# Vision-transformer tower on one core: groups of 6, 10, 10 and 6 images in tiles of any 128 tokens, with the work of the first and the last step in a new order

## The chip, the cores and the metric

The kernel runs on one core of a Trainium2 chip. The metric is the time of one execution on the device in microseconds (us); the time of a kernel is the median of its runs.

## The reference

32 images of 3 x 96 x 96 are cut into 36 patches each; with a class token an image has 37 tokens, so 1,184 tokens of 256 channels in all. What is computed, in order:

```
h = concat(class_token, patches @ W_lin.T + b_lin) + position_embeddings       # 32 x 37 x 256
X = layernorm(h)
V = X @ Wv;  K = exp(X @ Wk);  Q = sigmoid(X @ Wq)
S = cumsum(K * V, over tokens) / (cumsum(K, over tokens) + 1e-6)
h = h + (S * Q) @ Wc
X = layernorm(h)
up = quant(X) @ ternary(w1).T                    # 256 -> 1024, per-token 8-bit scale
y  = silu(depthwise_conv_3_taps(up, along tokens) + conv_b)
h  = h + quant(y) @ ternary(w2).T                # 1024 -> 256
```

`quant` scales each token by its largest magnitude and rounds to 8 bits; `ternary` divides a weight matrix by its mean magnitude, rounds and clips to -1, 0, 1. Cumulative sums and convolution run within one image.

## The kernel before

The order of work is written out by hand: each engine has its own instruction list, and semaphores tie them. The images go through in four groups, `SIZES = [8, 9, 9, 6]` (L39). A group is cut into tiles of at most three whole images, 111 tokens (`TI`, L36, L44): 3, 3, 3 and 2 tiles. Work on single tokens (embedding, layer norms, quantizing, hidden layer out and in) goes tile by tile with tokens on partitions; work along tokens (the sums of the attention, the convolution) goes for a whole group at once with channels on partitions. Many instructions therefore cost once per tile, whatever its tokens, and others grow with the group.

After a start (weights and x loaded, x and W_lin transposed, `embed` of group 0 and part of group 1) the list has four steps g = 0 to 3 and a tail. In step g the attention of group g is computed, the first half of the feed-forward layer (up, convolution) of group f = g - 1, the second half (silu, quantize, down) of group e = g - 2, and the embedding of group g + 1. PE's order is at L626 to L691, ACT's at L842 to L902, DVE's at L1135 to L1205, POOL's at L412 to L441. I call a step's start the start of its first instruction on PE, `project(g, "v")`.

PSUM is four pairs of banks, used in a ring (L77 to L84): `take(key)` on PE waits until the use four places earlier has been emptied by ACT or DVE. So a tile that is slow to be read holds up the use that comes four places later.

What the change and the argument touch:

- x comes in two halves of 16 images. `transpose_x` (PE, L472) and `collect_x` (ACT, L712; for the first half DVE's `collect_second_bank` takes the second bank) bring them to channel order. The second half is regrouped by POOL (L357), and step 0 transposes and copies all six chunks of it in a row, since group 1 (images 8 to 16) needs image 16.
- The positions plus bias, `pos_sb`, are loaded by ACT's queue three times over (L696 to L701) to fill 111 rows; POOL adds bias and positions (L339) and DVE adds the sum to each embedded tile (L928).
- `keep_busy` (L453) is filler on PE with no use but its activity. Twelve such matmuls stand ahead of chunks 4 and 5 of the first half.
- Per group, DVE runs `key_values`, `running_sums`, two `keys_reciprocal`, `running_mean`; POOL computes `gate` between them; `attn_out` (PE) needs the mean.
- `token_scales(f)` on DVE needs POOL's `centre(f)` and the root after it; POOL does `add_last_tap` of an earlier group ahead of `centre`. `scale_tokens`, `tokens_to_channels`, `collect_tokens`, `ffn_up`, `collect_up`, `hidden_to_channels`, `conv_middle`, `conv_sides` follow in that order for group f; `hidden_to_tokens`, `silu`, `hidden_max`, `hidden_scales`, `round_hidden`, `rounded_to_channels`, `collect_rounded`, `ffn_down`, `scale_down`, `add_residual` for group e.
- In the tail, group 2 (9 images) still has its second half to do and group 3 (6 images) its whole feed-forward layer. ACT rounds group 2's tiles there (`round_tile`, L894 to L896), between the parts of group 3's convolution.

## Time and profile before

| | us |
|---|---|
| median of 3 runs | 194.5 (193.25 to 196.14) |
| the profiled execution | 193.43 |
| its span, first to last instruction | 191.6 |
| PE busy in the span | 146.3 (76%) |
| DVE busy | 126.1 (66%) |
| ACT busy | 100.4 (52%) |
| POOL busy | 57.4 (30%) |
| mean granted TensorE clock | 0.893 of full |

Busy time counts computing instructions of each engine. PE and PEld are matmuls and weight loads on TensorE, DVE is VectorE, POOL is GpSimd. The averages hide that the stages have different limits: PE is busy in nearly all of step 1 and for little more than half of the tail.

### The profile page before, as it was taken

What the parts mean: (1) busy time and instruction counts of PE and PEld (TensorE: products, weight loads), DVE (VectorE), ACT (ScalarE), POOL (GpSimd) and SP (SyncE); (2) the same over time, 40 slices, a digit from 0 to 9 for tenths busy, and PEclk for the clock granted to TensorE, in tenths of its full rate; (3) what the DMA queues carried; (4) which work ended last, traced back from release to release, by engine and by line L of the source; (5) the groups of instructions that cost most, each with busy time, mean ns of one, the idle gap of its engine ahead of it and who ended that gap; (6) DMA issues with size and microseconds to landing.
All of it is one profiled execution on the core that took longest, in us unless ns stands there. A gap on an engine that the chain in (4) does not pass through costs nothing. (4 is left out here: it accounts for less than half of the span.)

```text
span 191.6 us, 2556 instructions
## 1 busy us (share of the span) xinstructions
PE 146.3 (76%) x894; PEld 116.7 (61%) x894; DVE 126.1 (66%) x254; ACT 100.4 (52%) x144; POOL 57.4 (30%) x76
## 2 busy tenths in 40 slices
PE   7897998965969999969994998946852893149274
PEld 5786786754746787648772878933632882139163
DVE  0173566999682991997999485779669426680622
ACT  0655311694314138755924877395780764593730
POOL 5010124933351330644093323806403310000400
PEclk9999999997888999999998599996999698556957
DMA  5999960000000000000000000110000010000011
GB/s 189 274 306 404 260 178 3 0 3 2 0 0 0 3 0 2 0 0 3 0 2 0 0 0 5 31 32 0 3 0 0 24 48 0 2 0 3 22 50 48
DMA packets 4568, 9.09 MB, mean 47 GB/s; under 512 B 910, under 2 KB 3340, under 8 KB 4428
## 3 DMA queue, kind: packets, MB, share of 16 engines
q1 hardware_dynamic: 4256, 8.70, 15.4%
q10 hardware_dynamic: 300, 0.23, 0.6%
q8 instruction: 7, 0.11, 0.2%
q14 instruction: 5, 0.04, 0.1%
HBM read 7.71 MB, written 1.21 MB: 47 GB/s over the span
## 5 line engine op out<-in xcount | busy, mean ns | idle before, releaser
L493 PE MATMUL pair<-linT,xT 128*111 128x256 f32 (+1 forms) x132 | 31.8, 397 | 4.0 <-ACT xT L720 3.6
L493 PEld LDWEIGHTS pair<-linT,xT 128*111 128x111 f32 (+1 forms) x132 | 23.5, 181 | 10.6 <-ACT xT L717 4.4
L757 ACT ACTIVATE y<-pair,cb_sb,cw_sb 128x333 f32<-128x333 f32 (+1 forms) x24 | 13.2, 623 | 9.4 <-PE pair L556 9.4
L545 PE MATMUL pair<-w1T,xqT 128*111 128x512 f16 (+1 forms) x44 | 12.7, 442 | 5.8 <-ACT xqT L834 3.4
L595 PE MATMUL pair<-w2T,q2T 128*111 128x256 f16 (+1 forms) x88 | 15.2, 350 | 1.3 <-ACT q2T L824 1.3
L1009 DVE SCALAR_TENSOR_TENSOR y<-pair,cw_sb,y 128x324 f32<-128x324 f32 (+1 forms) x24 | 11.9, 537 | 6.5 <-ACT y L757 3.8
L962 DVE RECIPROCAL krec<-ksum 128x333 f32<-128x333 f32 (+2 forms) x8 | 15.7, 1982 | 0.0
L556 PE MATMUL pair<-ident,up 111*128 111x111 f32 (+1 forms) x88 | 11.9, 286 | 4.8 <-DVE y L1018 3.5
L787 ACT ACTIVATE up<-pair,step 111x1024 f32<-111x1024 f32 (+1 forms) x10 | 10.7, 1113 | 9.3 <-PE pair L545 9.3
L409 POOL TENSOR_TENSOR o_sb<-o_sb,h 111x256 f32<-111x256 f32 (+1 forms) x9 | 6.3, 723 | 30.3 <-ACT o_sb L798 30.3
L595 PEld LDWEIGHTS pair<-w2T,q2T 128*111 128x111 f16 (+1 forms) x88 | 14.2, 175 | 1.7 <-issue 1.7
L556 PEld LDWEIGHTS pair<-ident,up 111*128 111x128 f32 (+1 forms) x88 | 10.3, 158 | 7.2 <-DVE y L1018 3.9
L581 PE MATMUL pair<-ident_h,act 111*128 111x111 f16 (+1 forms) x72 | 6.3, 259 | 9.5 <-ACT act L814 7.6
L511 PE MATMUL pair<-hnT,wk_sb 128*128 128x333 f32 (+2 forms) x32 | 10.6, 483 | 3.6 <-ACT hnT L725 3.6
L545 PEld LDWEIGHTS pair<-w1T,xqT 128*111 128x111 f16 (+1 forms) x44 | 6.1, 147 | 10.7 <-ACT xqT L834 3.7
L521 PE MATMUL pair<-wc_sb,x_flat 128*111 128x256 f32 (+1 forms) x44 | 10.7, 387 | 2.2 <-DVE y L1018 1.8
L343 POOL TENSOR_TENSOR rstd<-var,minus_half 111x1 f32<-111x1 f32 x6 | 5.3, 884 | 21.8 <-DVE var L1125 21.8
L581 PEld LDWEIGHTS pair<-ident_h,act 111*128 111x128 f16 (+1 forms) x72 | 5.4, 126 | 10.4 <-issue 6.8
L928 DVE TENSOR_TENSOR h<-pair,pos_sb 111x256 f32<-111x256 f32 (+1 forms) x11 | 4.4, 400 | 10.3 <-PE pair L493 10.2
L1026 DVE TENSOR_REDUCE amax<-act 111x1 f32<-111x1024 f32 (+1 forms) x9 | 10.4, 1211 | 1.1 <-ACT act L777 1.1
L511 PEld LDWEIGHTS pair<-hnT,wk_sb 128*128 128x128 f32 x32 | 6.6, 217 | 6.4 <-issue 2.4
L717 ACT COPY xT<-pair 128x288 f32<-128x288 f32 x12 | 8.0, 717 | 4.7 <-PE pair L482 4.7
(125 smaller groups left out, 317.4 us busy)
## 6 DMA issues: line engine op xcount, KB each, us to landing
x_flat<-in_x_dram SPq DMA_DIRECT2D x6, 576.0 KB, 12.9
up<-in_L_ffn_w_dram SPq DMA_DIRECT2D x1, 1024.0 KB, 12.5
act<-in_L_ffn_w_dram SPq DMA_DIRECT2D x1, 1024.0 KB, 17.0
out_dram<-o_sb SPq DMA_DIRECT2D x10, 96.0 KB, 1.7
lin_sb<-in_L_tok_W_lin_dram SPq DMA_DIRECT2D x1, 768.0 KB, 5.0
wk_sb<-in_L_attn_Wk_dram SPq DMA_DIRECT2D x1, 256.0 KB, 10.3
wv_sb<-in_L_attn_Wv_dram SPq DMA_DIRECT2D x1, 256.0 KB, 10.4
wq_sb<-in_L_attn_Wq_dram SPq DMA_DIRECT2D x1, 256.0 KB, 10.8
```

Of the source, the lines that this page charges most:

```text
L493: last = nc.tensor.matmul(ps[:n, j % 2, :D], xT[:, k, FIRST[g] * L + t0:FIRST[g] * L + t0 + n], linT[:, k, :], start=(k == 0), stop=(k == ...
L511: last = nc.tensor.matmul(ps[:, e, :T[g]], w_sb[:, d, e * P:(e + 1) * P], hnT(g)[:, d, :], start=(d == 0), stop=(d == KD - 1))
L521: last = nc.tensor.matmul(ps[:n, j % 2, :D], o_t(g)[:, d, t0:t0 + n], wc_sb[:, d, :], start=(d == 0), stop=(d == KD - 1))
L545: last = nc.tensor.matmul(ps[:n, b, :], xqT(f)[:, d, t0:t0 + n], w1T[:, d, b * BANK:(b + 1) * BANK], start=(d == 0), stop=(d == KD - 1))
L556: last = nc.tensor.transpose(ps[:, b, t0:t0 + n], up_t[:n, j, c0:c0 + P], ident[:n, :n])
L581: last = nc.tensor.transpose(ps[:, k * P:k * P + n], q2_of[f][:n, j, k * P:(k + 1) * P], ident_h[:n, :n])
L595: last = nc.tensor.matmul(ps[:n, j % 2, :D], q2T[:, j, k, :n], w2T[:, k, :], start=(k == 0), stop=(k == KH - 1))
L757: nc.scalar.activation(y_of[f][:, k, :], pair(("f1", f, i))[:, b, :T[f]], ACT.Identity, bias=cb_sb[:, k:k + 1], scale=cw_sb[:, k, 1:2]).th ...
L787: nc.scalar.activation(up_t[:n, j, :], ps[:n, :, :].rearrange("p b c -> p (b c)"), ACT.Copy, scale=step1[:n, j:j + 1]).then_inc(up_ok, 1)
L962: nc.vector.reciprocal(krec(g)[:, d, :], ksum(g)[:, d, :]).then_inc(krec_ok, 1)
L1009: last = nc.vector.scalar_tensor_tensor(yv[:, k, :, 1:], v[:, :, :L - 1], cw_sb[:, k, 0:1], yv[:, k, :, 1:], ALU.mult, ALU.add)
L1026: nc.vector.tensor_reduce(amax2[:n, j:j + 1], act_of[f][:n, j, :], AX.X, ALU.max, apply_absolute_value=True).then_inc(am2_ok, 1)
```

## The change

Groups are 6, 10, 10 and 6 images, and a tile is any 128 tokens of its group, which need not be whole images: 2, 3, 3 and 2 tiles (128 + 94, 128 + 128 + 114 tokens). Groups 0 and 1 now are exactly the first half of x. Since a tile can begin within an image, its positions are a rotated copy of the 37 rows: `pos_sb` is loaded once with 37 rows, and three matmuls with a selection matrix `pick` (built on POOL) make `pos_t`, which ACT copies out. These matmuls stand between chunks 3 and 4 of x ahead of the filler. The second half of x is transposed and copied in two parts, three chunks ahead of group 0's `attn_out` and three after group 1's keys. The order of the last step and of the tail is new on PE, ACT, DVE and POOL.

```diff
-    SIZES = [8, 9, 9, 6]
+    SIZES = [6, 10, 10, 6]
-    TILES = [[(i * L, min(TI, n - i) * L) for i in range(0, n, TI)] for n in SIZES]
+    TILES = [[(t0, min(P, t - t0)) for t0 in range(0, t, P)] for t in T]
-    R = TI * L
+    R = P
...
-    ring = [("lin", 0), ("lin", 1)] + [("x", 0, k) for k in range(KF)]
+    ring = [("lin", 0), ("lin", 1)] + [("x", 0, k) for k in range(4)] + [("pos",)] + [("x", 0, k) for k in range(4, KF)]
...
# POOL
+            nc.gpsimd.tensor_copy(pick[:, :].rearrange("p (i l) -> p i l", l=L),
+                                  ident[:L, :L].unsqueeze(1).to_broadcast([L, pick.shape[1] // L, L])).then_inc(pick_ok, 1)
...
-            for j in range(NT[1] - 1):
-                inv_root_tile(1, j)
+            inv_root_tile(1, 0)
             regroup(1)
+            inv_root_tile(1, 1)
...
             add_residual(G - 3)
+            round_hidden(G - 2)
             add_residual(G - 2)
# PE
+            def spread_positions():
+                ps = take(("pos",))
+                pe.wait_ge(pick_ok, 1)
+                pe.wait_ge(pos_ok, 1)
+                for j in range(NTM):
+                    at = j // 2 * D
+                    last = nc.tensor.matmul(ps[:, j % 2, at:at + D], pick[:, j * P:(j + 1) * P], pos_sb[:, :],
+                                            start=True, stop=True)
+                last.then_inc(pos_ps, 1)
...
-            transpose_x(0)
+            transpose_x(0, 0, 4)
+            spread_positions()
+            transpose_x(0, 4, KF)
...
             embed(1, 0)
             weight_sum()
-            embed(1, 1)
...
-                if e >= 0:
+                if e >= 0 and g < G - 1:
                     for j in range(NT[e]):
                         hidden_to_tokens(e, j)
                 project(g, "q", wq_sb, q_ps)
...
                     tokens_to_channels(f)
+                if g == G - 1:
+                    for j in range(NT[e]):
+                        hidden_to_tokens(e, j)
...
                 if g == 0:
-                    transpose_x(1)
+                    embed(1, 1)
                 if g + 1 < G and NT[g + 1] > 2:
                     embed(g + 1, 2)
+                if g == 0:
+                    transpose_x(1, 0, KF // 2)
+                    pe.wait_ge(wc_in, 16)
+                if g == G - 1:
+                    attn_out(g)
...
-                attn_out(g)
+                if g < G - 1:
+                    attn_out(g)
...
-                if e >= 0:
+                if e >= 0 and g < G - 1:
                     ffn_down(e)
                 if g + 1 < G:
                     to_channels(g + 1, "hnT", hn, hn_ok, hnT_ps)
                     project(g + 1, "k", wk_sb, k_ps)
+                if g == 0:
+                    transpose_x(1, KF // 2, KF)
+                    transpose_up_weights()
             tokens_to_channels(G - 1)
             for j in range(NT[G - 1]):
                 ffn_up(G - 1, j)
+            ffn_down(G - 3, 0, 2)
+            hidden_to_channels(G - 1, 0)
+            hidden_to_channels(G - 1, 1)
+            ffn_down(G - 3, 2)
             for j in range(NT[G - 2]):
                 hidden_to_tokens(G - 2, j)
-            for i in range(KH // 2):
+            for i in range(2, KH // 2):
                 hidden_to_channels(G - 1, i)
# ACT
-            for i in range(TI):
-                act.dma_start(pos_sb[i * L + 1:(i + 1) * L, :], pos[0, 1:, :]).then_inc(pos_in, 16)
...
+            act.dma_start(pos_sb[:, :], pos[0, :, :]).then_inc(pos_in, 16)
+            act.dma_start(add_sb[1:L, :], b_lin.unsqueeze(0).to_broadcast([L - 1, D])).then_inc(bias_in, 16)
+            act.dma_start(add_sb[0:1, :], cls[0, 0:1, :]).then_inc(cls_in, 16)
...
-            collect_x(0)
+            collect_x(0, 0, 4)
+            act.wait_ge(pos_ps, 1)
+            nc.scalar.copy(pos_t[:, 0:2, :], pair(("pos",))[:, :, :D])
+            nc.scalar.copy(pos_t[:, 2, :], pair(("pos",))[:, 0, D:2 * D]).then_inc(pos_t_ok, 1)
+            collect_x(0, 4, KF)
...
                 if g == 0:
-                    collect_x(1)
+                    collect_x(1, 0, KF // 2)
+                    keys(1)
+                    collect_x(1, KF // 2, KF)
                     act.wait_ge(w1T_ps, 1)
...
                     collect_tokens(f)
+                if g == G - 1:
+                    silu(e)
...
             scale_tokens(G - 1)
-            scale_down(G - 3)
             collect_tokens(G - 1)
             collect_up(G - 1, 0)
+            scale_down(G - 3, 0, 2)
+            conv_middle(G - 1, 0)
+            conv_middle(G - 1, 1)
+            scale_down(G - 3, 2)
             silu(G - 2)
-            for i in range(KH // 2):
-                conv_middle(G - 1, i)
-                if i < NT[G - 2]:
-                    round_tile(G - 2, i)
+            conv_middle(G - 1, 2)
+            conv_middle(G - 1, 3)
# DVE
-            tile_moments(1, 1)
             tile_normalise(1, 0)
-            tile_normalise(1, 1)
...
+                if 0 < g < G - 1:
+                    embed_add(g + 1, 0)
                 keys_reciprocal(g, 0)
                 if 0 < g < G - 1:
-                    embed_add(g + 1, 0)
+                    embed_add(g + 1, 1)
+                if g == 0:
+                    tile_moments(1, 1)
                 keys_reciprocal(g, 1)
-                if 0 < g < G - 1:
-                    embed_add(g + 1, 1)
+                if g == 0:
+                    tile_normalise(1, 1)
...
                     residual(g)
+                    second_moments(g)
                     if f >= 0:
                         conv_sides(f, 3)
-                    second_moments(g)
-
+                if g == G - 2:
+                    token_scales(g)
+            for j in range(NT[G - 3]):
+                hidden_max(G - 3, j)
+            hidden_scales(G - 3)
             residual(G - 1)
             second_moments(G - 1)
-            conv_sides(G - 2, 2)
+            conv_sides(G - 2, 0)
             token_scales(G - 1)
-            conv_sides(G - 2, 3)
+            for i in range(1, KH // 2):
+                conv_sides(G - 2, i)
             collect_up_last()
             conv_sides(G - 1, 0)
+            conv_sides(G - 1, 1)
             for j in range(NT[G - 2]):
                 hidden_max(G - 2, j)
             hidden_scales(G - 2)
-            for i in range(1, KH // 2):
-                conv_sides(G - 1, i)
+            conv_sides(G - 1, 2)
+            conv_sides(G - 1, 3)
```

## Rows read from the trace of the kernel before

**Rows 1.** Windows: start:end, length, busy us (instructions) by engine, PEclk, DMA share, GB/s

```profile
13.30:28.70 15.40, 14.29 (x80) 11.22 (x79) 8.50 (x28) 5.61 (x7) 2.40 (x4) 1.00 0.95 290
...
30.00:59.70 29.70, 23.22 (x122) 17.45 (x121) 25.02 (x42) 12.94 (x18) 15.27 (x12) 0.89 0.00 1
59.70:86.40 26.70, 24.37 (x137) 18.33 (x136) 19.20 (x41) 15.01 (x24) 8.60 (x9) 1.00 0.00 1
86.40:120.00 33.60, 29.60 (x179) 24.01 (x178) 26.55 (x52) 21.83 (x33) 12.95 (x15) 0.90 0.01 1
120.00:152.20 32.20, 21.21 (x139) 17.17 (x138) 25.43 (x52) 20.20 (x29) 11.65 (x16) 0.89 0.04 10
152.20:191.60 39.40, 20.90 (x151) 18.24 (x149) 17.02 (x32) 19.81 (x27) 3.53 (x5) 0.74 0.09 24
```

**Rows 2.** The chain that ended last, merged: start, length, engine, tile, line

```profile
148.24 4.30 PE pair L595 x24
...
161.39 3.39 DVE amax L1026 x3
```

**Rows 3.** Timeline of the start: start, length, engine, line, operation, idle before

```profile
12.78 1.48 PE L456 MATMUL pair<-busy 128*128 128x256 bf16 x12
13.31 0.73 POOL L339 TENSOR_TENSOR pos_sb<-pos_sb,add_sb 111x256 f32<-111x256 f32 x1 [10.03 <-DMA add_sb<-in_L_tok_b_lin_dram]
...
14.91 1.21 PE L482 MATMUL pair<-ident,x_r 96*128 96x96 f32 x12 [0.66 <-DVE x_r L909]
...
17.01 10.58 PE L493 MATMUL pair<-linT,xT 128*111 128x256 f32 x48 [0.45 <-DVE xT L919]
```

**Rows 4.** DMA queues of the page, ACT's queue: packets, MB, share of 16 engines

```profile
q10 hardware_dynamic: 300, 0.23, 0.6%
```

**Rows 5.** Timeline, step 0

```profile
37.85 2.79 PE L482 MATMUL pair<-ident,x_r 96*128 96x96 f32 x30
...
47.39 0.78 DVE L970 TENSOR_TENSOR x_flat<-x_flat,krec 128x592 f32<-128x592 f32 x1
...
49.80 0.42 DVE L928 TENSOR_TENSOR h<-pair,pos_sb 111x256 f32<-111x256 f32 x1 [1.63 <-PE pair L493]
...
50.49 2.79 PE L521 MATMUL pair<-wc_sb,x_flat 128*111 128x256 f32 x12
...
55.73 4.17 PE L511 MATMUL pair<-hnT,wk_sb 128*128 128x333 f32 x8 [0.95 <-ACT hnT L725]
```

**Rows 6.** Groups by form, whole span: line, operation, count, busy us, mean ns, idle before

```profile
L1026 DVE TENSOR_REDUCE amax<-act 111x1 f32<-111x1024 f32 x8 | 9.3, 1212 | 1.1 <-ACT act L777 1.1
...
L962 DVE RECIPROCAL krec<-ksum 128x333 f32<-128x333 f32 x4 | 8.9, 2225 | 0.0
...
L396 POOL TENSOR_SCALAR act<-act,inv,round_half 111x1024 f32<-111x1024 f32 x5 | 5.9, 1190 | 0.7 <-DVE inv L1035 0.7
```

**Rows 7.** Timeline, steps 1 and 2

```profile
84.42 1.42 POOL L404 TENSOR_TENSOR y<-y,x_flat 128x576 f32<-128x576 f32 x1 [2.42 <-DVE y L1009]
...
86.44 2.40 PE L511 MATMUL pair<-hnT,wv_sb 128*128 128x333 f32 x8
...
103.40 1.68 PE L545 MATMUL pair<-w1T,xqT 128*111 128x512 f16 x4 [2.44 <-DVE h L928]
...
114.54 2.78 PE L595 MATMUL pair<-w2T,q2T 128*111 128x256 f16 x24
...
120.05 1.67 PE L511 MATMUL pair<-hnT,wv_sb 128*128 128x222 f32 x8
```

**Rows 8.** Timeline, tail

```profile
152.36 0.36 PE L533 MATMUL pair<-ident_h,qr 111*128 111x111 f16 x4
...
165.22 1.24 ACT L814 ACTIVATE act<-act,round_half,inv 111x1024 f32<-111x1024 f32 x1 [5.00 <-DVE inv L1035]
...
167.21 1.23 ACT L814 ACTIVATE act<-act,round_half,inv 111x1024 f32<-111x1024 f32 x1
...
176.45 1.91 PE L569 MATMUL pair<-ident,xT 128*111 128x128 f32 x16
```

More of the change, by code:

```diff
@@ L73, in step_uses @@
-        use += (tiles("q2_", e) if down else []) + tiles("wc", g)
-        use += [("f1", f, KH // 2 - 1)] * up + (tiles("f2_", e) if down else [])
-        return use + [("hnT", g + 1), ("k", g + 1)] * nxt
-    ring = [("lin", 0), ("lin", 1)] + [("x", 0, k) for k in range(KF)]
+        turned = [("yT", e, j) for j in range(NT[e])] if down else []
+        use = [("v", g)] + turned * nxt + [("q", g)]
+        use += [("emb01", g + 1)] * (nxt and g > 0) + [("xqT", f)] * up + turned * (not nxt) + [("w2T",)] * (g == 1)
@@ new lines, in step_uses @@
+        use += ([("up", f, j) for j in range(NT[f])] if up else [])
+        use += [("emb1", 1)] * (g == 0) + [("emb2", g + 1)] * (nxt and NT[min(g + 1, G - 1)] > 2)
+        use += [("x", 1, k) for k in range(KF // 2)] * (g == 0)
+        use += (tiles("wc", g) if g == G - 1 else [])
+        use += [("f1", f, i) for i in range(KH // 2 - 1)] * up
+        use += (tiles("q2_", e) if down else []) + (tiles("wc", g) if nxt else [])
+        use += [("f1", f, KH // 2 - 1)] * up + (tiles("f2_", e) if down and nxt else [])
@@ L470, in transpose_lin, with transpose_x @@
                     last.then_inc(lin_ps, 1)
-            def transpose_x(half):
-                for k in range(KF):
+            def spread_positions():
[7 more added lines that the diff above has]
+                last.then_inc(pos_ps, 1)
+            def transpose_x(half, k0, k1):
+                for k in range(k0, k1):
                     c, f0 = k // 2, (k % 2) * P
@@ L486, in embed @@
                 t0, n = TILES[g][j]
-                ps = take(("emb01" if j == 0 else "emb2", g)) if j != 1 else pair(("emb01", g))
+                ps = take(emb_key(g, j)) if j != 1 or g == 1 else pair(("emb01", g))
                 if g == 0 and j == 0:
@@ L710, in _, with collect_x @@
                                pair(("lin", n))[:, :nb, :]).then_inc(lin_ok, 1)
-            def collect_x(half):
-                for k in range(KF):
+            def collect_x(half, k0=0, k1=KF):
+                for k in range(k0, k1):
                     act.wait_ge(x_ps, half * KF + k + 1)
```

84 lines of the change are left out of this document (37 added, 47 removed).

## The prediction

> **What bounds the kernel now.** I read the windows by stage first, then the chain of waits, then the timeline at the places that the change touches. The windows [rows 1] show that the limit moves. In step 1 (59.7 to 86.4) PE is busy 24.4 of 26.7 us: PE sets the pace. In step 0 it is DVE, 25.0 of 29.7. In step 2 PE (29.6) and DVE (26.6) share 33.6. In step 3 PE has 21.2 of 32.2 and DVE 25.4. In the tail no engine has more than 21 of 39.4 and the granted clock is 0.74: the engines take turns on one chain, so what counts there is the order of the work. The chain of waits [rows 2] reaches back into step 3 only. See in it two pieces: 4.30 us in which PE does group 1's down projection while group 3's quantized tokens wait to be transposed behind it, and 3.39 us of DVE maxima over group 2's hidden layer. A tile fewer anywhere (10 for 11) saves something only where its engine is on such a path; over the whole kernel the saving is not the twelfth that the count suggests.
>
> **The start.** An embedding tile costs PE 10.58 / 4 = 2.65 us [rows 3], twelve passes, two to a matmul, so the three selection matmuls of the same shape cost 3 x 0.44 = 1.3. They need the positions. Before, POOL could add these at 13.31 only, when the last of eight small loads was in; nobody waited, since the first DVE addition came later. Now PE waits there, and behind it stand the filler (1.48), chunks 4 and 5 of x, ACT's copies of both and every embedding. The fewer rows could land sooner; the lower bound is no wait at all (PE is there at 12.78), the upper one that they land when the DMA engines run out of other work, at 28.7 [rows 1]. I take the landing of the nearest row, 13.3, as unchanged. Then the addition (0.73: fewer rows, the same width), the matmuls and the filler end at 16.8 instead of 14.26; the embedding began 2.75 after the filler, 0.66 of it a wait for patches that is over by then [rows 3], so it begins at 18.9 instead of 17.0: +1.9. With no wait at all it is +0.65. ACT's two new copies of 512 and 256 columns lie beside the filler. `pick` on POOL is built while POOL waits for the load.
>
> How a small load is spread bears on this. ACT's queue moved 300 packets [rows 4]: 6 x 36 + 2 x 3 = 222 rows, and 78 more, which is one ending for each of 12 engines for a load of 36 rows and of 3 for one of 3 rows. The Trainium skill, in DMA: Bandwidth & Descriptors, section "Why a DMA increments its semaphore by 16 and not by 1", says that a load uses the largest number of engines up to 16 that divides its rows. By that rule 37 rows, a prime, go to a single engine, one after the other. The same page says (Queues, rings and completion order) that an engine takes turns between queues. No run here shows a load of 37 rows. By this rule the sum would be later by whatever that engine's turns cost; it is the last rival below.
>
> **Step 0.** Three embedding tiles instead of four stand ahead of the weight sum, which DVE needs next: 18.9 + 3 x 2.65 = 26.9 instead of 17.0 + 10.6 = 27.6, so DVE is 0.7 early. Its chain to group 0's mean is shorter by columns: a reciprocal costs 2225 / 333 = 6.7 ns a column [rows 6], so two with 74 columns fewer save 1.0; scans and products, shortened by the same quarter, I put at 0.8. The mean ended at 48.2 [rows 5], so now at 45.7, and POOL's extra root ahead of the gate makes that about 46. `attn_out` began only at 50.49, behind the embedding of tile (1, 2), which had waited for the second half of x; that wait is gone, so it starts at 46.0. Late next is tile (1, 2)'s own norm: its addition came at 49.80 and group 1's keys 5.9 later [rows 5]; it is now behind the mean, at 45.9, and the keys come at 51.8. They took 4.17, where the same shape took 2.40 at full clock in step 2 [rows 7]: PE had had little to do and ran them mostly at 1.2 GHz; it has little again, so I take 4.17 x 370 / 333 = 4.6. Behind them now stand 18 of the second half's transposes (18 x 2.79 / 30 = 1.7) and the 16 of w1 at the same price (1.5), which lay in a wait before. Step 1 starts at 51.8 + 4.6 + 1.7 + 1.5 = 59.6 instead of 59.7: **-0.1**. Bounds: if the keys run at full clock (2.7), -2.0; if the transposes run at half clock too, +1.6. ACT copies x (twice a chunk) beside all this; `project(1, "v")` needs the pair of chunk 3, which is empty by the time PE has done w1.
>
> **Step 1.** Up and convolution of 6 instead of 8 images, and a tile fewer, save PE a little more than ten instead of nine images add to the projections (3 x 0.27, from 2.40 in [rows 7]); but DVE, with 19 us of work before, gets the longer chain: the additions now stand ahead of the reciprocals, so the second reciprocal waits for PE's embedding, and each column instruction grows by 37 of 333. I put it at **+0.3** (-1 to +1.5).
>
> **Step 2.** A tile fewer of group 0 saves a third of 2.78 = 0.93 on PE between the convolution and the next keys [rows 7], 1.21 on DVE (one maximum, [rows 6]), and PE's wait of 2.44 for the addition of tile (3, 1) ends, since that now stands ahead of the reciprocal. Against it: 11% on reciprocals (0.5), and 0.9 by the same share on scans and convolution. And DVE now does `conv_sides(0, 3)` after the three tiles' second moments, not ahead of them: POOL's tap (84.42, 1.42 long, [rows 7]) and the `centre` queued behind it, which DVE's `token_scales` waits for, come about 1.6 later, and group 2's products are queued behind that. Together 1.4 + 1.6 - 1.2 - 2.4 - 0.9 = -1.5; yT and q2 transposes of the missing tile give perhaps 0.6: **-2.1** (-3.5 to 0).
>
> **Step 3.** From its start at 120.05 to group 3's quantized transposes at 152.36 [rows 7, 8] it is 32.3. The down projection of group 1, 4.3 with its start [rows 2], goes behind `ffn_up(3)`: -4.4. Group 2's tokens no longer wait behind three silu: about -2.0. POOL's tap and centre of group 2 come later, as in step 2, +1.1; four convolution parts 11% larger, +0.9. The sum is **-4.4** (-6 to -1).
>
> **The tail.** From 152.36 to the rounding of group 2 at 165.22 it was 12.9. Now the 4.3 of the down projection and ACT's three copies of it lie in this stretch, but group 3's first convolution parts, for which DVE's maxima waited, start earlier: +1.4. From there to group 3's transposes at 176.45 it was 11.2, because ACT rounded a tile only every 1.99 (165.22, 167.21), between convolution parts. POOL rounds them in a row at 1.19 each [rows 6], with the convolution already under way: about 7.8, **-3.4**. The last 15 us are alike: two tiles then and now. POOL's last `add_residual` waits behind its rounding and costs nothing, since the last stores are those of group 3.
>
> **Sum.** -0.1 + 0.3 - 2.1 - 4.4 + 1.4 - 3.4 = -8.3. The profiled execution took 193.43, 1.8 of it outside its span of 191.6, so it becomes 185.1; it stands 1.07 under the median, so the median goes from 194.5 to **186**.
>
> **Rivals.** (a) More than that: positions land before PE asks for them (-1.2) and the keys of group 1 run at full clock (-1.9), and step 1 keeps its PE saving (-1): **182**. For it: 74 rows instead of 222, all issued early. Against: PE still idles before these keys.
>
> (b) Given back: DVE stays the bound of step 2, so that its 2.1 don't come, and the down projection in the tail stays on the path with its copies instead of hiding behind the convolution, 4.3 instead of 1.4: 186 + 2.1 + 2.9 = **191**, no measurable change. For it: DVE's 26.6 of 33.6 in step 2, and the low clock of the tail. Against: DVE stood idle in the tail before the maxima.
>
> (c) Slower: the position load. If the one engine that carries the 37 rows serves the large loads between them, the selection matmuls and all that follows start late by the difference. With 290 GB/s on 16 engines [rows 1] one moves 18 GB/s; if every row waits for some 6 KB of another queue (0.33), 37 rows take 13 to 15 us, a landing near 16 and 189 us; if for more, the landing goes towards 28.7 and the time to 186 + 15.4 = **201**. From a landing at 21.6 it is slower than before, from 25.5 by over 2%. It is the rule named above that speaks for it; the 78 endings agree with its first half. Against: the load is issued first, into queues that are still empty.
>
> **Numbers.** Forecast 0.57, (a) 0.13, (b) 0.20, (c) 0.10. 2%, about what a measurement of this kernel can tell from no change, is 190.6 and 198.4. Faster: the forecast, (a): 0.70. Same: (b) and a little of (c): 0.22. Slower: 0.08. The forecast's own range with the bounds of its terms is 181 to 190; to leave out no more than 2 in 10 the range runs from 180.5 to 194.
>
> **What would show it.** POOL's position addition near 13.3 and the first embedding at 18.9; `attn_out(0)` near 46; step starts at about 60, 87 and 118; group 3's quantized transposes 28 us after the last of these; roundings on POOL 1.2 apart; group 3's yT near 168. Wrong would be a long idle of PE ahead of the selection matmuls, a PE wait for a pair that DVE's maxima or convolution hold in step 2, or a longer stretch from the quantized transposes to the rounding than 15 us.

## The result, and the profile after

The changed kernel takes **180.16 us** (median of 4 runs, 179.54 to 182.34) against 194.08 for the kernel before in the same comparison (193.25 to 196.14): the ratio is 0.926, 95% interval 0.916 to 0.936. In a second comparison it was 180.39 against 195.15, 0.921 (0.915 to 0.927). The forecast was 186, with a range of 180.5 to 194: the sign was right, the gain was 14 and not 8.3, and the time lies 0.3 under the low end of the range.

The windows of the kernel after, at the same landmarks as [rows 1] (steps 1 to 3 and the tail up to the last instruction; columns as there):

```profile
57.70:83.60 25.90, 23.74 (x126) 17.72 (x123) 19.41 (x41) 15.43 (x25) 8.32 (x9) 1.00 0.00 1
83.60:114.40 30.80, 26.97 (x155) 20.75 (x154) 26.49 (x51) 20.77 (x30) 11.74 (x13) 0.94 0.00 1
114.40:142.10 27.70, 18.81 (x116) 15.55 (x114) 24.27 (x50) 19.23 (x27) 11.77 (x15) 0.78 0.03 9
142.10:180.50 38.40, 25.31 (x172) 19.32 (x172) 17.57 (x35) 18.63 (x27) 7.82 (x9) 0.76 0.09 27
```

See two things. Step 1 is still PE's, 23.74 of 25.90. And in the last two rows PE's granted clock is 0.78 and 0.76 where [rows 1] has 0.89 and 0.74: the new order is shorter, but in step 3 PE now works at a lower clock.

Stretch by stretch, from the PE timelines of the two profiled executions, beside what the prediction put there (the keys are `project(g, "k")`, the quantized transposes `tokens_to_channels`, yT is `hidden_to_tokens`, the rounding `round_hidden` or `round_tile`, and q2 `rounded_to_channels`; the number behind a name is the group):

| stretch | before | after | difference | forecast |
|---|---|---|---|---|
| start to first embedding | 17.01 | 20.02 | +3.0 | +1.9 |
| from there to step 1 | 42.73 | 37.68 | -5.1 | -2.0 |
| step 1 | 26.70 | 25.93 | -0.8 | +0.3 |
| step 2 | 33.61 | 30.83 | -2.8 | -2.1 |
| step 3, to group 3's quantized transposes | 32.31 | 27.73 | -4.6 | -4.4 |
| from there to the rounding of group 2 | 12.86 | 14.69 | +1.8 | +1.4 |
| from there to group 3's yT | 11.23 | 8.39 | -2.8 | -3.4 |
| the rest | 15.15 | 15.23 | +0.1 | 0 |
| sum (spans 191.6 and 180.5) | | | -11.1 | -8.3 |

The profiled execution of the changed kernel, 182.34, was the longest of its four, as are those of e1, e3 and e5 below; the other 2.8 of the 13.9 between the medians is scatter between executions, which no trace here takes apart.

The start of the kernel after, PE and POOL (columns as in [rows 3]):

```profile
7.44 2.79 PE L484 MATMUL pair<-ident,lin_sb 128*128 128x128 f32 x12 [1.39 <-DMA lin_sb<-in_L_tok_W_lin_dram]
...
9.84 0.72 POOL L354 TENSOR_TENSOR pos_sb<-pos_sb,add_sb 37x256 f32<-37x256 f32 x1 [6.05 <-DMA add_sb<-n_L_tok_class_token_dram]
...
15.16 1.56 PE L495 MATMUL pair<-pos_sb,pick 37*128 37x256 f32 x6
...
20.02 8.01 PE L520 MATMUL pair<-linT,xT 128*128 128x256 f32 x36 [0.45 <-DVE xT L959]
```

The positions were added at 9.84, earlier than the 13.31 of [rows 3]; what came late is W_lin, whose transposes waited 1.39 for its load and began at 7.44. Two lines of the profile's page after: ACT's queue (columns as in [rows 4]) and the load of W_lin (engine of issue, KB, us from issue to landing):

```profile
q10 hardware_dynamic: 88, 0.08, 0.2%
...
lin_sb<-in_L_tok_W_lin_dram SPq DMA_DIRECT2D x1, 768.0 KB, 6.6
```

W_lin landed 6.6 us after its issue. In the kernel before, the same line of the page, and W_lin's transposes on PE:

```profile
lin_sb<-in_L_tok_W_lin_dram SPq DMA_DIRECT2D x1, 768.0 KB, 5.0
...
5.89 1.50 PE L468 MATMUL pair<-ident,lin_sb 128*128 128x128 f32 x12 [0.41 <-DMA lin_sb<-in_L_tok_W_lin_dram]
```

Step 0 after, PE:

```profile
46.95 3.75 PE L548 MATMUL pair<-wc_sb,x_flat 128*128 128x256 f32 x8 [3.68 <-DVE h L968]
...
52.76 2.73 PE L538 MATMUL pair<-hnT,wk_sb 128*128 128x370 f32 x8 [1.01 <-ACT hnT L763]
55.32 1.65 PE L509 MATMUL pair<-ident,x_r 96*128 96x96 f32 x18
```

The keys of group 1 took 2.73, not the 4.6 of the forecast, and the projection of step 1 began at 57.70. A piece of step 3 after and the tail, PE and POOL; the tail answers to [rows 8]:

```profile
119.98 1.27 PE L560 MATMUL pair<-ident_h,qr 128*128 128x128 f16 x6 [2.35 <-ACT qr L783]
121.04 5.34 PE L596 MATMUL pair<-ident,y 128*128 128x128 f32 x24
...
142.19 0.74 PE L560 MATMUL pair<-ident_h,qr 128*128 128x128 f16 x4 [1.88 <-ACT qr L783]
...
143.65 3.53 PE L572 MATMUL pair<-w1T,xqT 128*128 128x512 f16 x8 [0.72 <-ACT xqT L871]
...
156.88 3.56 POOL L411 TENSOR_SCALAR act<-act,inv,round_half 128x1024 f32<-128x1024 f32 x3 [4.53 <-DVE inv L1076]
...
158.21 2.13 PE L608 MATMUL pair<-ident_h,act 128*128 128x128 f16 x16 [3.41 <-POOL act L411]
...
161.29 4.14 PE L622 MATMUL pair<-w2T,q2T 128*128 128x256 f16 x24
```

The three roundings run in one go of 3.56 on POOL, and group 3's yT begins at 165.27. `ffn_up(3)` (143.65) takes 3.53 for two tiles, where two tiles of the same sizes, group 0's, take 1.89 in step 1; the down projection of group 2 (161.29) takes 4.14. Windows over three of the stretches where PE ran slowly; the granted clock is the figure behind POOL's:

```profile
119.90:126.10 6.20, 5.99 (x30) 5.50 (x31) 6.06 (x7) 5.27 (x7) 2.24 (x2) 0.50 0.06 17
142.20:147.20 5.00, 4.25 (x14) 1.79 (x15) 0.98 (x2) 2.08 (x3) 0.00 (x0) 0.52 0.02 3
156.90:161.30 4.40, 2.77 (x25) 2.29 (x26) 2.77 (x8) 2.04 (x2) 3.53 (x3) 0.54 0.00 0
```

0.50 to 0.54: the lower of the two levels, 1.2 GHz, nearly throughout. Each follows waits of PE: 2.35 us ahead of 119.98, 3.07 and 1.88 ahead of 138.82 and 142.19, 3.41 ahead of 158.21. That the waits are the cause was tested with e8 and e9 below. In the tail it is paid in full: in the chain of waits after (start, length, engine, tile, line) the slow pieces of PE stand in turn with DVE's maxima and POOL's rounding:

```profile
143.65 3.53 PE pair L572 x8
...
152.89 3.47 DVE amax L1067 x3
...
156.88 3.57 POOL act L411 x3
...
161.50 3.93 PE pair L622 x24
```

### The profile page after: what moved, and what is told of

It is laid out like the page before. It is cut to its first block and busy times, and to the rows that moved or that the text cites. A ratio compares the mean times of both kernels' runs of the same rounds, so it can differ in the third digit from the quotient of the medians.

```text
span 180.5 us, 2424 instructions
## 1 busy us (share of the span) xinstructions
PE 141.8 (79%) x844; PEld 112.4 (62%) x844; DVE 122.2 (68%) x244; ACT 95.3 (53%) x137; POOL 57.3 (32%) x76
## 5 line engine op out<-in xcount | busy, mean ns | idle before, releaser
L520 PE MATMUL pair<-linT,xT 128*128 128x256 f32 (+2 forms) x120 | 27.2, 380 | 0.5 <-DVE xT L959 0.5
L520 PEld LDWEIGHTS pair<-linT,xT 128*128 128x128 f32 (+2 forms) x120 | 21.6, 182 | 4.9 <-ACT xT L755 0.7
L795 ACT ACTIVATE y<-pair,cb_sb,cw_sb 128x370 f32<-128x370 f32 (+1 forms) x24 | 13.2, 624 | 9.0 <-PE pair L583 9.0
L548 PE MATMUL pair<-wc_sb,x_flat 128*128 128x256 f32 (+2 forms) x40 | 13.0, 482 | 6.0 <-DVE h L968 3.7
L1003 DVE RECIPROCAL krec<-ksum 128x222 f32<-128x222 f32 (+1 forms) x8 | 15.8, 1985 | 0.0
L583 PE MATMUL pair<-ident,up 128*128 128x128 f32 (+2 forms) x80 | 10.6, 281 | 3.8 <-DVE y L1059 3.1
L622 PE MATMUL pair<-w2T,q2T 128*128 128x256 f16 (+2 forms) x80 | 12.6, 324 | 0.7 <-ACT q2T L862 0.7
L1050 DVE SCALAR_TENSOR_TENSOR y<-pair,cw_sb,y 128x360 f32<-128x360 f32 (+1 forms) x24 | 11.7, 534 | 1.4 <-ACT x_flat L805 1.1
L572 PE MATMUL pair<-w1T,xqT 128*128 128x512 f16 (+2 forms) x40 | 11.3, 433 | 1.2 <-ACT xqT L871 0.7
L596 PE MATMUL pair<-ident,y 128*128 128x128 f32 (+2 forms) x64 | 10.5, 330 | 0.4 <-DVE xT L1059 0.3
```

Source lines behind the costliest of these rows:

```text
L520: last = nc.tensor.matmul(ps[:n, j % 2, :D], xT[:, k, FIRST[g] * L + t0:FIRST[g] * L + t0 + n], linT[:, k, :], start=(k == 0), stop=(k == ...
L548: last = nc.tensor.matmul(ps[:n, j % 2, :D], o_t(g)[:, d, t0:t0 + n], wc_sb[:, d, :], start=(d == 0), stop=(d == KD - 1))
L572: last = nc.tensor.matmul(ps[:n, b, :], xqT(f)[:, d, t0:t0 + n], w1T[:, d, b * BANK:(b + 1) * BANK], start=(d == 0), stop=(d == KD - 1))
L583: last = nc.tensor.transpose(ps[:, b, t0:t0 + n], up_t[:n, j, c0:c0 + P], ident[:n, :n])
L596: last = nc.tensor.transpose(ps[:n, k // 4, at:at + P], y_of[f][:, k, t0:t0 + n], ident[:, :])
L622: last = nc.tensor.matmul(ps[:n, j % 2, :D], q2T[:, j, k, :n], w2T[:, k, :], start=(k == 0), stop=(k == KH - 1))
```

## The experiments

Twelve runs were made; the edits are against the changed kernel unless said otherwise, and three dots mark what is left out of them. First their times and stretches (us; emb: start of the first embedding; step 0: from there to step 1's start; step 3: to group 3's quantized transposes; tail: from there to group 3's yT; the ratio is to the kernel before in the same comparison, whose median was 195.15 for e1 to e4, 193.83 for e5 to e8, 193.85 for e9 to e11 and 195.99 for e12, so that ratios from different comparisons differ by that too: e11 has e1's time and a higher ratio):

| kernel | emb | step 0 | step 1 | step 2 | step 3 | tail | median | ratio (95%) |
|---|---|---|---|---|---|---|---|---|
| before | 17.01 | 42.73 | 26.70 | 33.61 | 32.31 | 24.09 | | 1 |
| e1 | 19.64 | 37.64 | 25.94 | 30.80 | 27.72 | 23.04 | 180.39 | 0.921 (0.915 to 0.927) |
| e2 | 20.50 | 37.70 | 25.92 | 30.82 | 33.47 | 24.07 | 190.80 | 0.976 (0.970 to 0.983) |
| e3 | 17.47 | 43.54 | 26.78 | 34.88 | 25.65 | 23.27 | 186.84 | 0.957 (0.950 to 0.965) |
| e4 | 19.19 | 37.77 | 25.96 | 29.43 | 26.67 | 25.05 | 181.85 | none given |
| e5 | 18.05 | 39.48 | 27.61 | 28.70 | 27.72 | 23.07 | 179.11 | 0.924 (0.916 to 0.932) |
| e6 | 18.66 | 37.66 | 25.93 | 30.82 | 27.72 | 23.05 | 179.67 | 0.921 (0.911 to 0.930) |
| e7 | 20.24 | 37.88 | 25.93 | 29.42 | 26.67 | 25.35 | 183.37 | 0.947 (0.937 to 0.958) |
| e8 | 19.44 | 37.61 | 25.94 | 30.28 | 26.91 | 21.02 | 177.55 | 0.917 (0.909 to 0.924) |
| e9 | 16.54 | 38.64 | 25.89 | 30.28 | 26.98 | 19.30 | 173.87 | 0.900 (0.895 to 0.906) |
| e10 | 19.89 | 37.30 | 26.28 | 31.92 | 26.70 | 22.91 | 183.42 | 0.950 (0.944 to 0.956) |
| e11 | 19.51 | 37.43 | 25.92 | 28.72 | 26.94 | 25.01 | 180.41 | 0.936 (0.929 to 0.944) |
| e12 | 17.12 | 39.11 | 25.87 | 29.57 | 27.26 | 19.30 | 173.25 | 0.889 (0.883 to 0.895) |

**e1: the changed kernel again**, as it stands.

> The changed kernel again, for an execution to lay beside the others of this chip. Both theories: about 180 us, ratio to the kernel before 0.92 to 0.935. If the late start of the profiled execution (first embedding at 20.0, W_lin landed 1.6 later than before) was of that execution alone, the first embedding is at 18.4 or before here; if the 37-row load holds up W_lin, it is at 20 again.

It came out as after, stretch for stretch: the embedding began at 19.64, not at 18.4 or before, so the late start was not of one execution alone.

**e2 and e3: the two halves of the change.** e2 is the changed kernel with the last step and the tail in the order of before, on all engines; e3 is the kernel before with the new order of the last step and the tail, and nothing else. In both, the rounding of group 2 belongs to the order: on ACT in the old one, on POOL in the new. The core of e3's edit:

```diff
-                if e >= 0:
+                if e >= 0 and g < G - 1:
                     for j in range(NT[e]):
                         hidden_to_tokens(e, j)
...
             for j in range(NT[G - 1]):
                 ffn_up(G - 1, j)
+            ffn_down(G - 3, 0, 2)
+            hidden_to_channels(G - 1, 0)
+            hidden_to_channels(G - 1, 1)
+            ffn_down(G - 3, 2)
```

> The changed kernel with the last step and the tail in the old order on PE, ACT, DVE and POOL (ten images in it now). Theory A, the order of the last step and the tail is worth what the two traces show for them, 4.6 + 1.0: 185.5 to 187 us. Theory B, the groups and the tile fewer carry the gain in these stages too and the order is worth under 2: 180 to 182.

> The kernel before with only the new order of the last step and the tail (groups 8, 9, 9, 6, whole images, x as before). Theory A: 188 to 189.5 us, some 5 to 6 less than before. Theory B: 192.5 or more.

The order alone is worth 8.3 (195.15 to 186.84). In e3's profiled execution (the longest of its four, 188.59) step 3 is 6.7 shorter and the tail 0.8, while steps 0 and 2, in which the edit moves next to nothing, are 0.8 and 1.3 longer. On the new groups the order is worth 10.4 (190.80 to 180.39); of these the traces show 6.8 in the two stretches that it changes (5.8 in step 3, 1.0 in the tail). Groups, tiles, positions and x without the order are worth 4.4 (195.15 to 190.80); but for the split of x (e4) no run takes these apart. So the order comes first, with more than either expectation gave it: 190.8 lies above both of e2's, 186.84 below both of e3's.

**e4: the second half of x in one piece**, ahead of `attn_out(0)`.

```diff
-                    transpose_x(1, 0, KF // 2)
+                    transpose_x(1, 0, KF)
...
-                    transpose_x(1, KF // 2, KF)
                     transpose_up_weights()
```

> The changed kernel with all six chunks of the second half of x transposed and copied in a row ahead of attn_out(0). Theory A, attn_out has slack behind the norm of tile (1, 2), and the three chunks behind group 1's keys lie on the path: 0.5 to 1 us faster than the changed kernel. Theory B, copying in the gaps is what made step 0 shorter: 2 to 4 us slower.

Neither. The keys of group 1 came 34.3 after the first embedding and not 32.7, but the 18 transposes of 1.65 behind them were gone: step 0 is 37.77, as without the edit. The ranges of the times (179.77 to 182.74, and 178.85 to 181.85 for e1) overlap. Splitting x into two gaps buys nothing that can be measured.

**e5: the positions in two loads**, of 36 rows and 1.

```diff
-            pool.wait_ge(cls_in, 16)
+            pool.wait_ge(cls_in, 32)
...
-            act.dma_start(pos_sb[:, :], pos[0, :, :]).then_inc(pos_in, 16)
+            act.dma_start(pos_sb[1:L, :], pos[0, 1:, :]).then_inc(pos_in, 16)
+            act.dma_start(pos_sb[0:1, :], pos[0, 0:1, :]).then_inc(cls_in, 16)
```

> The changed kernel with its position load in two, 36 rows and 1 row, instead of one load of 37 rows. In the four traces with the one load, W_lin's transposes began at 7.40 to 7.90; in the two with the loads of before at 5.85 and 5.89. Theory A: the 37 rows sit on one DMA engine, and W_lin's share on that engine is late for them. Then the transposes begin at 6.2 or earlier, the first embedding 1.3 to 1.7 us earlier than its 19.2 to 20.5, and the time falls to about 179. Theory B: the 37 rows are not what W_lin waits for. Then the transposes begin at 7.4 to 7.9 as before and the time stays at 180.4.

The page of e5, the same two lines, and its PE timeline:

```profile
q10 hardware_dynamic: 100, 0.08, 0.3%
...
lin_sb<-in_L_tok_W_lin_dram SPq DMA_DIRECT2D x1, 768.0 KB, 5.2
```

```profile
6.04 1.68 PE L484 MATMUL pair<-ident,lin_sb 128*128 128x128 f32 x12
...
18.05 8.01 PE L520 MATMUL pair<-linT,xT 128*128 128x256 f32 x36 [0.46 <-DVE xT L960]
...
50.98 4.33 PE L538 MATMUL pair<-hnT,wk_sb 128*128 128x370 f32 x8 [1.01 <-ACT hnT L764]
...
80.89 4.42 PE L538 MATMUL pair<-hnT,wk_sb 128*128 128x370 f32 x8 [1.02 <-ACT hnT L764]
```

Theory A's mechanism holds: W_lin lands after 5.2, its transposes begin at 6.04, the embedding at 18.05. In the nine traces with one load of 37 rows W_lin landed 6.3 to 7.0 after its issue, in the five without it 5.0 to 5.3. The ratio does not show the gain (0.924, against 0.921 with one load); it is known to 0.008 either way, and 1.5 us would make 0.008. In the profiled execution the keys of group 1 take 4.33 and those of group 2 4.42, against 2.73 each: steps 0 and 1 give back 1.8 and 1.7. (Step 2 gains 2.1: `attn_out(2)` happened to run at full clock, 2.83.) That execution took 181.72, the longest of the four; the others took 178.30 to 179.51 at a mean granted clock of 0.894 to 0.904, against 0.867 in it. Whether they paid for the keys too is not shown. The windows over both keys of e5 and, last, over group 1's keys after:

```profile
50.90:55.10 4.20, 4.12 (x8) 2.38 (x9) 1.64 (x7) 0.00 (x0) 1.28 (x3) 0.61 0.00 0
80.80:85.10 4.30, 4.21 (x8) 2.45 (x9) 2.53 (x11) 0.00 (x0) 2.90 (x5) 0.60 0.00 0
```

```profile
52.70:55.30 2.60, 2.54 (x8) 1.57 (x9) 1.65 (x7) 0.00 (x0) 1.46 (x3) 1.00 0.02 6
```

The same eight matmuls, at a granted clock of 0.61 and 0.60 there and 1.00 here. Nothing that runs in those stretches was changed, and the wait ahead of the keys is the same 1.01.

**e6: no filler behind the selection matmuls.**

```diff
-                        keep_busy(ps, (18, 8, 12)[c])
+                        keep_busy(ps, (18, 8, 0)[c])
```

> The changed kernel without the twelve filler matmuls behind the selection matmuls. Theory A: the filler's 1.49 us lie on the path to the first embedding since the selection matmuls stand ahead of it; the embedding begins about 1.3 us earlier, at 18.3 to 18.8, runs its 8.01 at full clock, and the time falls to about 179. Theory B: PE's clock falls without it, the three embedding tiles take up to 16 instead of 8.01 us, and the time rises by 2 to 6.

From W_lin's transposes to the embedding it took 11.1 (7.57 to 18.66), where the other kernels with the selection matmuls and this filler took 11.8 to 12.8, and the three tiles still took 8.01. So about 1 of the filler's 1.49 lay on the path, as theory A says; the time (179.67, 0.921) is too coarse to show it.

**e7: the rounding of group 2 back on ACT.**

```diff
             add_residual(G - 3)
-            round_hidden(G - 2)
...
             silu(G - 2)
+            round_tile(G - 2, 0)
             conv_middle(G - 1, 2)
+            round_tile(G - 2, 1)
             conv_middle(G - 1, 3)
+            round_tile(G - 2, 2)
```

> The changed kernel with the rounding of group 2 in the tail back on ACT, between the parts of group 3's convolution, all else as changed. Theory A (the step in the prediction): ACT's roundings come 1.99 apart, the third ends 2 to 2.4 later than on POOL, group 3's yT moves from 23.1 to 25.1 or more after group 3's quantized transposes, and the time rises by 2 to 3.4 to 182.5 to 184. Theory B: the gain of the tail came from the order, ACT is idle there now; the time stays within 0.7 of 180.4.

Theory A. ACT's roundings in e7, with a part of the convolution between them:

```profile
154.53 1.24 ACT L851 ACTIVATE act<-act,round_half,inv 128x1024 f32<-128x1024 f32 x1 [1.70 <-DVE inv L1078]
...
156.52 1.23 ACT L851 ACTIVATE act<-act,round_half,inv 128x1024 f32<-128x1024 f32 x1
```

1.99 apart as in [rows 8]; from the first of them to group 3's yT it is 10.96 (154.53 to 165.49), after 8.39. Some 0.7 of that is the clock: group 2's down projection took 4.77 here and 4.14 after; in e4 and e11, where POOL rounds and it took 4.81 and 4.80, the stretch is 9.06 and 9.05. So the rounding on POOL is worth about 1.9. The kernel is 3.0 slower than e1 and 3.7 slower than e6 of its own comparison.

**e8: filler on PE in its long waits**, each a little shorter than the wait as it was.

```diff
+                    if j == 0:
+                        keep_busy(ps, (0, 0, 12, 0)[g])
+                        pe.wait_ge(o_ok, g + 1)
...
+                keep_busy(ps, (0, 0, 18, 14)[f])
...
+                if (f, j) in ((1, 2), (G - 2, 0), (G - 1, 0)):
+                    keep_busy(pair(("q2_2" if j == 2 else "q2_01", f)), (0, 11, 26, 36)[f])
...
+                if (f, j) == (1, 2):
+                    keep_busy(pair(("q2_2", f)), 22)
...
```

> The changed kernel with filler matmuls on PE in its long waits: 12 ahead of group 2's attn_out (idle 1.81), 18 and 14 ahead of the quantized transposes of groups 2 and 3 (idle 2.35, 1.88), 11 and 22 around the last q2 tile of group 1 (1.55, 3.07), 26 and 36 ahead of the q2 transposes of groups 2 and 3 in the tail (3.41, 4.66). Theory A: behind each of these waits PE runs at a granted clock near 0.50, and what it does there is on the path: yT(1) 5.34 instead of 2.78, up(3) 3.53 instead of 1.93, down(2) 4.14 instead of 2.8, down(3) 3.57 instead of 1.9, attn_out(2) 4.30 instead of 2.83. With filler these run at full clock and 5 to 7 us go: 173.5 to 175.5. Theory B: DVE, ACT and POOL set the pace of the last step and the tail whatever PE's clock; the time stays at 179 to 181, or grows where a filler overruns its wait.

```profile
119.80 2.80 PE L600 MATMUL pair<-ident,y 128*128 128x128 f32 x24
...
141.26 1.90 PE L576 MATMUL pair<-w1T,xqT 128*128 128x512 f16 x8 [0.72 <-ACT xqT L879]
...
157.25 4.12 PE L630 MATMUL pair<-w2T,q2T 128*128 128x256 f16 x24
...
165.04 4.10 PE L472 MATMUL pair<-busy 128*128 128x256 bf16 x36 [1.93 <-ACT o_sb L844]
```

Both in part. yT(1) fell from 5.34 to 2.80 and `ffn_up(3)` from 3.53 to 1.90, as theory A says. But step 3 as a whole lost 0.8 only: DVE, whose convolution parts end the waits of PE there and which is busy for 24.65 of its 26.91, sets its pace, as theory B says. The tail lost 2.0. The time, 177.55, lies between the two theories, and its ratio's interval (0.909 to 0.924) overlaps with e1's. The filler ahead of `attn_out(2)`, too, stands behind the wait for its PSUM pair and not in it: PE idled 1.72 all the same (1.81 in e1), and `attn_out(2)` began 22.4 into step 2 where it began 21.2 in e1; it took 2.75 instead of 4.34, so 0.35 of that is left. Two things were left over: group 2's down projection still took 4.12, and the last filler began 1.93 late, behind ACT's read of its PSUM pair, and overran: group 3's q2 came 7.78 behind its yT and not 6.57.

**e9: these two mended, and the start of e5 and e6.** Beside the fillers of e8, shortened where one overran, and e5's two loads: filler between group 2's q2 tiles and ahead of `attn_out(0)` and of the keys.

```diff
...
-                        keep_busy(ps, (18, 8, 12)[c])
+                        keep_busy(ps, (18, 8, 0)[c])
...
+                if key == "k" and g > 0:
+                    keep_busy(ps, 6)
...
+                        keep_busy(ps, (15, 0, 12, 0)[g])
...
+                if f == G - 2 or (f, j) == (G - 1, 0):
+                    keep_busy(pair(("q2_2" if j == 2 else "q2_01", f)), (26, 4, 5)[j] if f == G - 2 else 23)
...
```

> The changed kernel with the position load in 36 rows and 1, without the twelve fillers behind the selection matmuls, and with filler in PE's waits: 15 ahead of attn_out(0), 6 ahead of the keys of groups 1 to 3, 12 ahead of attn_out(2), 18 and 14 ahead of the quantized transposes of groups 2 and 3, 5 behind the latter, 26 behind the last q2 tile of group 1, 26, 4 and 5 ahead of the q2 tiles of group 2, 23 ahead of those of group 3. Theory A (what a stage gains is kept only where PE's clock holds behind its waits): the first embedding at about 17 instead of 19.6, group 1's keys in 2.7 and not 4.33 as with the earlier start alone, group 2's down projection in 2.8 and not 4.1, the q2 transposes of group 3 at 6.6 behind yT instead of 7.8; against the kernel with filler alone 2.4 + 1.3 + 1.2 less, so 172.5 to 174.5. Theory B: the earlier start is given back in step 0 or 1 whatever the filler: 176.5 to 178.

```profile
16.54 8.01 PE L520 MATMUL pair<-linT,xT 128*128 128x256 f32 x36 [0.44 <-ACT xT L768]
...
43.47 3.36 PE L472 MATMUL pair<-busy 128*128 128x256 bf16 x15 [3.67 <-DVE h L981]
...
50.21 2.76 PE L540 MATMUL pair<-hnT,wk_sb 128*128 128x370 f32 x8 [0.26 <-ACT hnT L776]
...
117.95 2.80 PE L604 MATMUL pair<-ident,y 128*128 128x128 f32 x24
...
155.01 2.79 PE L634 MATMUL pair<-w2T,q2T 128*128 128x256 f16 x24
```

Windows over the same work as the first and the last of the three windows after, group 2's quantized transposes with yT(1) (here with the filler ahead of them) and group 2's rounding with its q2:

```profile
114.40:120.60 6.20, 5.43 (x50) 4.62 (x49) 5.96 (x11) 4.33 (x7) 3.41 (x4) 1.00 0.13 38
...
151.00:155.00 4.00, 3.40 (x41) 2.47 (x39) 2.80 (x9) 2.03 (x2) 3.54 (x3) 1.00 0.00 0
```

Theory A. The embedding begins at 16.54, the keys stay at 2.76, group 2's down projection takes 2.79, and the clock is 1.00 where it was 0.50 to 0.54. With 173.87 (0.900 of before) it beats both kernels.

Of the 3.5 won at the start 2.5 is left at step 1 (55.18 against 57.70), and the lines show where the rest went. The filler ahead of `attn_out(0)` begins at 43.47, 26.93 behind the first embedding. That is where `attn_out(0)` itself began in the kernel after (20.02 to 46.95), so the filler stands behind the wait and puts `attn_out(0)` off by 3.15; running it in 2.04 and not 3.75 gives back 1.7, and the keys come 0.9 later behind the first embedding than in the kernel after (33.7 and 32.7). Whether they would keep their clock without that filler was not run.

**e10: DVE's additions behind the reciprocals** in steps 1 and 2, as before.

```diff
-                if 0 < g < G - 1:
-                    embed_add(g + 1, 0)
                 keys_reciprocal(g, 0)
                 if 0 < g < G - 1:
-                    embed_add(g + 1, 1)
+                    embed_add(g + 1, 0)
...
                 keys_reciprocal(g, 1)
+                if 0 < g < G - 1:
+                    embed_add(g + 1, 1)
```

> The changed kernel with DVE's additions of the next group's embedding behind the reciprocals in steps 1 and 2, in the order of before. Theory A (the prediction's steps): PE waits again some 2.4 for the addition of tile (3, 1) in step 2, where it now waits 0.47; step 1 gets shorter by up to 1.1 because the second reciprocal no longer waits for PE's embedding; in all 1 to 2.4 slower. Theory B: the additions lie beside other work in both places; step 1 stays at 25.9, step 2 at 30.8, the time within 0.7 of 180.4.

The third up projection of step 2, after and in e10:

```profile
98.28 1.07 PE L572 MATMUL pair<-w1T,xqT 128*114 128x512 f16 x4 [0.49 <-DVE h L968]
```

```profile
100.41 1.26 PE L572 MATMUL pair<-w1T,xqT 128*114 128x512 f16 x4 [2.79 <-DVE h L968]
```

The wait of PE is back, 2.79 against 0.49, and the kernel is 3.0 slower than e1 and than e11 of its own comparison. Step 2 is 1.1 longer than in e1, although `attn_out(2)` took 2.83 in it and not 4.34. But step 1 got longer, 26.28 against 25.94, not shorter: half of theory A.

**e11 and e12: the fourth convolution part ahead of the second moments**, as before; e11 in the changed kernel, e12 in that of e9.

```diff
-                    second_moments(g)
                     if f >= 0:
                         conv_sides(f, 3)
+                    second_moments(g)
```

> The changed kernel with the fourth part of the convolution ahead of the second moments on DVE in steps 1 and 2, in the order of before. Theory A (the prediction's steps): POOL's last tap and the centring behind it come about 1.6 earlier, and with them the next token scales; steps 2 and 3 lose 1.1 to 1.6 each, the time falls by 1.5 to 2.5. Theory B: the centring then waits for moments that come as much later as the tap comes earlier; the steps stay at 30.8 and 27.7, the time within 0.7 of 180.4.

> The kernel with the earlier start and filler in PE's waits (873.. 173.87 us, 0.9003 of before), and in it the fourth part of the convolution ahead of the second moments on DVE in steps 1 and 2. Alone in the changed kernel this order shortened step 2 from 30.83 to 28.72, of which attn_out(2) running at full clock by itself was 1.47, and left the time where it was; with filler attn_out(2) is at full clock either way. Theory A (the prediction's price for the order, 1.6 in step 2): step 2 falls from 30.28 to about 28.7 and the time to 172 to 172.7. Theory B (the gain of step 2 was the clock's): step 2 falls by 0.6 at most and the time stays at 173.3 to 174.3.

In e11 step 2 fell by 2.1, but there `attn_out(2)` ran at full clock (2.83 against 4.34 in e1), and 2.0 came back in the tail: the time is unchanged. With the clock held, POOL in e9 and then in e12:

```profile
110.30 1.72 POOL L419 TENSOR_TENSOR y<-y,x_flat 128x720 f32<-128x720 f32 x1 [5.32 <-DVE y L1063]
112.00 1.38 POOL L394 TENSOR_SCALAR cen<-h,nmean 128x256 f32<-128x256 f32 x3
```

```profile
110.62 1.73 POOL L419 TENSOR_TENSOR y<-y,x_flat 128x720 f32<-128x720 f32 x1 [5.32 <-DVE y L1063]
112.62 1.38 POOL L394 TENSOR_SCALAR cen<-h,nmean 128x256 f32<-128x256 f32 x3 [0.27 <-DVE var L993]
```

In e12 the centring waits 0.27 for DVE's variance, which the tap no longer hides. From the start of step 2 it begins 30.5 in (82.10 to 112.62) and 30.9 in e9: the order is worth 0.4 there, 0.7 for the step, and 0.3 of it is lost in step 3. So the outcome is nearest to theory B, which allowed 0.6: of the 2.1 that step 2 lost in e11, 1.5 was the clock of `attn_out(2)` and about 0.6 the order. The time, 173.25, is not measurably other than e9's 173.87; the ratio is lower (0.889), but against another comparison's kernel before (195.99, there 193.85).

## Why the prediction was right in sign and short in size

**The start** was forecast at +1.9 and cost +3.0. The reason given, PE waiting for the positions, was wrong: they were there at 9.84. What the 37 rows held up was another load, W_lin's, by 1.6 (5.0 to 6.6), and e5 shows it by taking the 37 rows away. W_lin's transposes began 1.55 later (7.44; 5.89 in the kernel before), and from them to the embedding it took 12.58 instead of 11.12, with the selection matmuls' 1.5 (15.16 to 16.65) in it: together the 3.0. **Rival (c)** thus had its mechanism half right. ACT's queue moved 88 packets: 74 rows (37 + 36 + 1) and 14 endings, which are 1 + 12 + 1; in e5 100, with 36 + 1 rows for the positions, so 12 + 1 + 12 + 1 = 26 endings. By these counts the load of 37 rows went to one engine. The Trainium skill gives the rule in DMA: Bandwidth & Descriptors, section "Why a DMA increments its semaphore by 16 and not by 1": the largest number of engines up to 16 that divides the rows, and 37, a prime, has none but 1; the counts agree. It was not that load that came late, though, as the rival had it. The filler behind the selection matmuls was counted as on the path; e6 bears that out for about 1 of 1.49.

**Step 0 is where the prediction failed.** The term that failed is the price of group 1's keys. It put them at 4.6 "mostly at 1.2 GHz", because PE had had little to do before; they took 2.73 at 1.00, the lower bound that it gave (2.7), and the same 2.73 in all nine profiled executions with one load of 37 rows. That slot is 2.0 of the 3.0 by which this stretch beat its forecast; the 18 transposes and those of w1 behind it, put at 3.2, took 2.4, and the keys came at 32.7 instead of 32.9 behind the first embedding. The price was not absurd: one execution of e5 ran the same work 2 us earlier, behind the same wait, and paid 4.33. What decides between the two prices no run here shows; reading one of them off the kernel before was the error. `attn_out(0)` started at 46.95, 26.9 behind the first embedding (27.1 in the forecast), but ran at 1.2 GHz and took 3.75; that hid beside the norm of tile (1, 2), which POOL scaled only at 50.34.

Of the 5.8 between the forecast and the median, 2.8 lie between the traces (-11.1 for -8.3): step 0 brought 3.0, and what the other stretches brought and cost cancels but for 0.2. The other 3.0 lie between executions: the forecast put the median 1.1 above the profiled execution, as it was in the kernel before, and it came out 2.2 below it.

**Step 1** was put at +0.3 and was -0.8: PE kept its saving, since DVE's longer chain did not reach PE's path. e10 shows that the additions' place ahead of the reciprocals costs step 1 nothing. **Step 2**: -2.1 forecast, -2.8 measured. The gain from PE's wait was right (2.44 in [rows 7], 0.49 after, 2.79 again in e10). The charge of 1.6 for the later tap was too high: e12 puts the order at 0.4 to 0.7.

**Step 3 and the tail** came out in every stretch within 0.6: -4.6 for -4.4, +1.8 for +1.4, -2.8 for -3.4, and e3 and e7 confirm that order and rounding do it. Below the stretches it fits less well, so the near sums are in part luck. In step 3 the order took 5.8 (e2 to e1) where the prediction had 6.4, and the rest of the change cost 1.2 (before to e2) where it had 2.0. The two misses of the tail add up: it gained 1.0 and not 2.0. And there is a second size that the sum leaves out. The new order leaves waits on PE behind which it worked at the lower clock: yT(1) took 4.50 in e3 and 5.34 after, `ffn_up(3)` 3.66 and 3.53, and e9 shows 3.7 more in the tail and 0.7 in step 3 to be had with the clock held.

**The rivals.** The outcome is nearest to (a), 182: its three conditions held, but only the keys at full clock and step 1's saving brought time; the positions were early and brought nothing. (b) is refuted: step 2's 2.1 came (-2.8), and the stretch of the tail with the down projection cost 1.8, near the forecast's 1.4 and far from 4.3.

**Open:** the medians differ by 2.8 more than the profiled executions. e9's six runs spread over 3.2 us too (172.70 to 175.89) although its mean granted clock lies between 0.97 and 0.98 in all of them, so PE's clock is not the whole of that scatter. Which part of the gain of 4.4 without the order belongs to the tiles, the groups or the positions is open too.

## What to carry to other kernels

A piece of TensorE work behind a wait has two prices, here up to a factor of 1.9 apart (yT(1): 5.34 and 2.80), and which one it pays can differ between runs that have the same wait ahead of it: put both into the range, and look at the granted clock of each stretch before calling a stage bound by its engine. When an order is already tuned, filler on PE in its known waits, a little shorter than the wait and into PSUM that is free, can still be worth several us (here 180.4 to 173.9 with the earlier start); check in the trace that the filler runs in the wait and not behind it, and that the engine behind can use the time. A small load can cost by what it holds up, so look at the landings of the loads beside it.

## What the runs showed of the hardware that was not expected

- Work behind a wait of PE of about 2 us could run at the lower clock, and the same wait did not always bring it. `attn_out(2)` took 4.30 behind 1.81 of idling in the kernel after, at a granted clock of 0.64, and 2.83 behind 1.81 in e4, at 1.00, with the same work at 1.00 ahead of it in both:

```profile
104.84 4.30 PE L548 MATMUL pair<-wc_sb,x_flat 128*128 128x256 f32 x12 [1.81 <-DVE y L1059]
```

```profile
104.11 2.83 PE L548 MATMUL pair<-wc_sb,x_flat 128*128 128x256 f32 x12 [1.81 <-DVE y L1057]
```

- Behind its wait, yT(1) took 4.30 to 5.34 in all nine traces with the new order and no filler, and 2.80 in all three with filler.
- A saving upstream could go together with slower work of PE downstream. In the profiled execution of e5 2.0 us at the start met keys at a granted clock of 0.61. In e11 step 2 was 2.1 shorter and the tail 2.0 longer: `ffn_down(1)`'s first two tiles took 3.18 and not 1.91, group 2's down projection 4.80 and not 4.14. It need not be so: in e5 step 2 was 2.1 shorter and the tail unchanged (23.07).
- A load of 37 rows, 0.04 MB, on one DMA engine (by the counts above) went with a later landing of the 768 KB load beside it: 6.3 to 7.0 us after its issue in nine traces, 5.0 to 5.3 in the five without that load.
